# A slice's mean and squares on ScalarE in place of bn_stats on VectorE

## The chip, the cores and the metric

The kernel runs on one core of a Trainium2 chip. The metric is the device time of one execution in microseconds (us). Its engines work side by side, each through its own list of instructions, and wait for each other by semaphores: TensorE (PE in the profile), VectorE (DVE), ScalarE (ACT), GpSimd (POOL) and SyncE (SP), which issues the DMAs. A transfer has a semaphore of its own that tells of its landing.

## The reference, cut to what matters

For a batch of 8 images of 512 channels and 64 x 64 pixels in float32 two layers are computed:

```python
x = x + attention(group_norm(x))     # on 4 x 4 blocks of pixels: 256 queries, keys, values
x = x + block(group_norm(x))         # LayerNorm, a selective scan (Mamba), LayerNorm, projection
```

The group norm takes mean and variance over 16 channels and all pixels of an image:

```python
v = x.reshape(B, 32, C // 32, H, W)
m = mean(v, axis=(2, 3, 4)); s = var(v, axis=(2, 3, 4))
gn = (v - m) / sqrt(s + 1e-5)
```

The attention needs, of the same image, the sums over 4 x 4 blocks and over runs of 16 pixels. So before an image can begin, all of it has been read once, and of every channel the mean, the variance and these two kinds of sums are known. The scan of the second layer, `h = exp(dt*A)*h + (dt*x)*B; y = sum(h*C)`, runs over 4096 pixels for 4 chunks of 128 channels (256 inner channels each) and 16 states, and is most of the work.

## The kernel before, in words

An image is 8 tiles (slices) of 512 pixels; a tile holds 4 items (the chunks of channels, 128 partitions), and an item 16 steps, one for each state. A step s is: ScalarE makes `exp(dt*A)` for two halves (L777, tile DA), VectorE or GpSimd makes the input `dt*x*B` (tile U in RING, L1130 on VectorE for 12 of 16 states, L1447 on GpSimd for 4), VectorE runs two scans (L1150, into H in RING), GpSimd multiplies by C (L1460, into G in RING), and TensorE adds that up in PSUM (YP). U, H and G are rings of 4 steps. DA has one buffer, so the exponential of the next step waits for the scan of this one, half by half.

All engines' lists are written by functions named `window(tile, w)`: one window is the 16 steps of one item, and between the steps stands the rest of the work at fixed places. For tile t the windows are w = 2, 3, 4, 5; w % 4 is called j. In the window of an item the front of the next item is made: TensorE's convolution and projections, ScalarE's copies, Silu (two table loads) and the softplus that gives dt, four operations on GpSimd (dt_first, dt_poly, dt_sum, dt_x), and ScalarE's copy DTP of the product (L847). With j = 3 this front stands one step later (d = 1). `gate` (L1156) on VectorE multiplies the finished item; it waits for TensorE's sum of the last step, which follows GpSimd's last product. The windows j = 0 and j = 1 hold the second LayerNorm and the output projection (`finish`, L1180, four times in j = 1), j = 2 the first LayerNorm of the next tile (L1166, L852 and GpSimd's L1490).

While image b is computed, the statistics of image b + 1 are taken, slice by slice. SyncE loads a slice into XT (`load_stat`), and VectorE works on it in a window with `stat`: `slice_moments` (L1186, four bn_stats over 128x512, into ST), `slice_rows` (L1190, sums over 4 pixels, into S4, which the profile calls S) and `slice_blocks` (L1196 and L1198, the two kinds of sums, into XS and XA), which raises stats_done. There are 8 slices an image: w = 3 of tiles 0 to 5 and w = 5 of tiles 4 and 5. So in the loop over 7 images there are 42 windows of the first kind and 14 of the second; the last image has none. In tile 6, `aggregate` (L1268, bn_aggr) joins the slices' numbers, and the attention of the next image runs between the steps of the tiles 6 and 7 (`coming`). The slices of image 0 are taken at the start, before anything else, with three buffers.

Of the kernel before, what the change touches and what calls it, by code (L numbers as in the profile page):

```python
# [18 lines left out]
P = 128  # L19
NCH = CH // P  # L20
# [5 lines left out]
T = 512  # L26
# [24 lines left out]
def block_ssm_kernel(nc, x, wqkv, bq, bk, bv, norm_g, norm_b, w_in, conv_w, conv_b, w_x, w_dt, dt_b,  # L51
                     a_log, d_param, w_out, w_proj, proj_b, skip, eye, group_mean, out):
    with ExitStack() as ctx:  # L53
# [6 lines left out]
        def sem(name):  # L60
# [44 lines left out]
        ST = sb("ST", [P, NCH, NT, 6])  # L105
# [61 lines left out]
        (s4_ready, stats_done, x_aggr, gmean_ready, gmean_kept, dev_ready, gvar_ready, glog_ready, grstd_ready, gshift_ready,  # L167
# [3 lines left out]
            sem(n) for n in ("s4_ready", "stats_done", "x_aggr", "gmean_ready", "gmean_kept", "dev_ready", "gvar_ready",  # L171
# [45 lines left out]
        def _(sp):  # L217
# [9 lines left out]
            def load_wq(a):  # L227
                sp.wait_ge(stats_done, a * NT + NT)
                load_w(WT, 0, wq_loaded)
# [30 lines left out]
            def load_stat(b, t):  # L260
                sp.wait_ge(stats_done, b * NT + t)
                sp.dma_start(XT, x_slice(b, t)).then_inc(x_stat, 16)
# [85 lines left out]
            for t in range(NT):  # L348
                if t > 2:
                    sp.wait_ge(stats_done, t - 2)  # L350
# [16 lines left out]
            sp.wait_ge(stats_done, NT - 2)  # L367
            load_w(WT, 0, wq_loaded)
            sp.wait_ge(stats_done, NT)
# [399 lines left out]
        def _(act):  # L769
# [114 lines left out]
            def window(tile, w, first=False, front=True, ln1=True, ln2=True, new=False, shifted=False, coming=None, kept=True,  # L884
                       kept_before=True):
# [3 lines left out]
                for s in range(NS):  # L889
# [58 lines left out]

                    if coming is not None:
# [27 lines left out]
                        if j == 0:  # L977
                            if s == 0:
                                value_copy(coming, 0)
                            if s == 10:  # L980
                                value_copy(coming, 1)
                            if s == 14:
                                prob(coming)

# [97 lines left out]

            act.wait_ge(w_loaded, 16 * W_LOADS)
# [12 lines left out]
            with act.Fori(0, BATCH - 1) as b:  # L1096
                for t in range(NT - 2):
                    for w in range(2, 2 + ITEMS):
                        window(b * NT + t, w)
                for w in range(2, 4):  # L1100
                    window(b * NT + (NT - 2), w, coming=b + 1)
                window(b * NT + (NT - 2), 4, coming=b + 1, kept=False)
                window(b * NT + (NT - 2), 5, coming=b + 1, kept=False, kept_before=False)
                window(b * NT + (NT - 1), 2, new=True, coming=b + 1, kept=False, kept_before=False)
                window(b * NT + (NT - 1), 3, shifted=True, kept=False, kept_before=False)
                window(b * NT + (NT - 1), 4, kept_before=False)
                window(b * NT + (NT - 1), 5)
# [10 lines left out]
        def _(dve):  # L1118
# [64 lines left out]
            def slice_moments(t, src):  # L1183

                for k in range(NCH):
                    dve.bn_stats(ST[:, k, bass.ds(t, 1), :].rearrange("p o n -> p (o n)"), src[:, k, :])  # L1186

# [14 lines left out]
            def window(tile, w, stat=None, first=False, front=True, ln1=True, ln2=True, new=False, coming=None):  # L1202
# [4 lines left out]
                for s in range(NS):  # L1207
# [18 lines left out]
                    if stat is not None:  # L1226
                        b, t = stat
                        if s == 3:
                            dve.wait_ge(x_stat, (b * NT + t) * 16 - (NT * 16 - 16))
                            slice_moments(t, XT)  # L1230
                        if s == (9 if j == 3 else 12):
                            slice_rows(XT)
                        if s == (12 if j == 3 else 14):
                            slice_blocks(t, b * NT + t + 1)
# [29 lines left out]
            def aggregate(a):  # L1264
                dve.wait_ge(stats_done, a * NT + NT)
# [80 lines left out]
            def attention():  # L1346
                dve.memset(HS[:, :, :, :], 0.0).then_inc(state_zeroed, 1)
                dve.memset(XN[:, :, 0:HALO], 0.0).then_inc(halo_kept, 1)
                aggregate(0)
# [27 lines left out]

            for t in range(NT):
                dve.wait_ge((x_pro_f, x_pro_e, x_pro_t)[t % 3], t // 3 * 16 + 16)
                src = (XF, XE, XT)[t % 3]  # L1380
                slice_moments(t, src)
                if t > 0:
                    dve.wait_ge(stats_done, t)
# [201 lines left out]
```

## Time and profile before

| | |
|---|---|
| median of 3 runs | 16080.29 us (16077.08 to 16094.26) |
| the profiled execution's own time | 16090.54 us |
| its span, first to last instruction | 16088.7 us |
| mean granted TensorE clock | 0.947 of full speed |
| VectorE busy | 14823.6 us (92%) |
| GpSimd busy | 14788.2 us (92%) |
| TensorE busy | 14186.2 us (88%) |
| ScalarE busy | 11509.9 us (72%) |

Busy time is the sum over an engine's instructions on data; waiting is not in it. A group of instructions in the profile is named by its line, its engine, its operation, and the tiles that it writes and reads (written<-read). A bracket at the end of a timeline row is the time that the engine was idle before the instruction, and what ended it. The 256 windows of 16 steps fill nearly the whole span, so a mean window lasts some 62 us.

### The profile page before, as it was taken

What the parts mean: (1) busy time and instruction counts of PE and PEld (TensorE: products, weight loads), DVE (VectorE), ACT (ScalarE), POOL (GpSimd) and SP (SyncE); (2) the same over time, 40 slices, a digit from 0 to 9 for tenths busy, and PEclk for the clock granted to TensorE, in tenths of its full rate; (3) what the DMA queues carried; (4) which work ended last, traced back from release to release, by engine and by line L of the source; (5) the groups of instructions that cost most, each with busy time, mean ns of one, the idle gap of its engine ahead of it and who ended that gap; (6) DMA issues with size and microseconds to landing.
All of it is one profiled execution on the core that took longest, in us unless ns stands there. A gap on an engine that the chain in (4) does not pass through costs nothing. (4 is left out here: it accounts for less than half of the span.)

```text
span 16088.7 us, 151421 instructions
## 1 busy us (share of the span) xinstructions
PE 14186.2 (88%) x30720; PEld 5741.6 (36%) x30720; DVE 14823.6 (92%) x13024; ACT 11509.9 (72%) x18891; POOL 14788.2 (92%) x6275
## 2 busy tenths in 40 slices
PE   6988989889898898888889888899888898888888
PEld 2333333333333333333333333333333333333333
DVE  6999999999999999999999999999999999999998
ACT  5777767777677767777677776777767777677776
POOL 5999989999899989999899998999989999899998
PEclk8999999999999999999999999999999999999999
DMA  3444444444444444444444444444444444444444
GB/s 131 156 163 163 159 153 162 162 164 153 157 157 160 163 155 158 159 160 169 150 156 162 157 169 149 158 163 161 163 148 161 164 160 166 150 153 164 156 154 139
DMA packets 739082, 2537.63 MB, mean 158 GB/s; under 512 B 77241, under 2 KB 78017, under 8 KB 721729
## 3 DMA queue, kind: packets, MB, share of 16 engines
q1 hardware_dynamic: 738112, 2527.45, 46.1%
q8 instruction: 273, 4.47, 0.1%
q14 instruction: 697, 5.70, 0.1%
HBM read 2376.15 MB, written 150.99 MB: 157 GB/s over the span
## 5 line engine op out<-in xcount | busy, mean ns | idle before, releaser
L1460 POOL TENSOR_TENSOR RING<-RING,CS 128x1024 f32<-128x1024 f32 x4096 | 9597.9, 2363 | 1036.2 <-DVE RING L1150 973.3
L1150 DVE TENSOR_TENSOR_SCAN RING<-DA,HS,RING 128x512 f32<-128x512 f32 x8192 | 9946.1, 1265 | 496.9 <-ACT DA L777 451.1
L388 PE MATMUL YP<-RING,EYE 128*128 128x512 f32 x16384 | 8172.0, 632 | 1400.6 <-POOL RING L1460 1307.3
L777 ACT ACTIVATE DA<-ITEM,AN 128x512 f32<-128x512 f32 x8192 | 5495.8, 684 | 3017.5 <-DVE RING L1150 3001.5
L388 PEld LDWEIGHTS YP<-RING,EYE 128*128 128x128 f32 x16384 | 3126.8, 198 | 5995.0 <-issue 3596.3
L1130 DVE TENSOR_TENSOR RING<-DTP,BS 128x1024 f32<-128x1024 f32 x3072 | 3687.7, 1205 | 129.0 <-ACT DTP L847 117.6
L1447 POOL TENSOR_TENSOR RING<-ITEM,BS 128x1024 f32<-128x1024 f32 x1024 | 2421.3, 2365 | 10.0 <-DMA BS<-bc_rows 0.3
L388 PE MATMUL FL<-XN,WC 128*128 128x512 f32 x4096 | 1913.9, 611 | 9.8 <-ACT XN L866 4.6
L388 PEld LDWEIGHTS FL<-XN,WC 128*128 128x128 f32 x4096 | 821.4, 201 | 1087.4 <-issue 1079.1
L791 ACT ACTIVATE ITEM<-FL,COL 128x512 f32<-128x512 f32 x512 | 348.9, 682 | 1056.8 <-PE FL L388 1056.6
L388 PE MATMUL FL<-LS,WP 128*128 128x512 f32 x2048 | 983.2, 603 | 6.1 <-POOL LS L1482 6.1
L1465 POOL TENSOR_TENSOR ITEM<-ITEM,EX 128x1024 f32<-128x1024 f32 x256 | 606.0, 2367 | 171.7 <-ACT EX L832 171.7
L1156 DVE TENSOR_TENSOR YZ<-ITEM,YP 128x1024 f32<-128x1024 f32 x256 | 310.5, 1213 | 473.2 <-PE YP L388 473.2
L787 ACT ACTIVATE HS<-RING 128x2 f32<-128x2 f32 x3648 | 694.7, 190 | 1.5 <-DVE RING L1150 1.5
L388 PE MATMUL FL<-ROWS,WDT 8*128 8x512 f32 x1024 | 587.7, 654 | 103.6 <-ACT ITEM L809 45.8
L1474 POOL TENSOR_TENSOR ITEM<-ITEM,YZ 128x1024 f32<-128x1024 f32 x256 | 601.6, 2350 | 38.7 <-POOL YZ L1469 3.0
L388 PE MATMUL FL<-LS,MEAN 128*128 128x512 f32 x1024 | 515.3, 628 | 128.7 <-ACT LS L876 128.7
L1469 POOL TENSOR_TENSOR YZ<-YZ,EM 128x1024 f32<-128x1024 f32 x256 | 606.1, 2368 | 0.0
L1478 POOL TENSOR_TENSOR ITEM<-ITEM 128x1024 f32<-128x1024 f32 x256 | 602.3, 2353 | 0.1
L388 PEld LDWEIGHTS FL<-LS,WP 128*128 128x128 f32 x2048 | 388.4, 192 | 525.6 <-issue 523.3
L388 PE MATMUL FL<-XN,WZ 128*128 128x512 f32 x1024 | 491.1, 602 | 20.5 <-ACT ITEM L791 20.5
L388 PE MATMUL FL<-YZ,WO 128*128 128x512 f32 x1024 | 507.7, 618 | 1.3 <-DVE YZ L1156 1.3
(125 smaller groups left out, 10879.3 us busy)
## 6 DMA issues: line engine op xcount, KB each, us to landing
BS<-bc_rows SPq DMA_DIRECT2D x2048, 512.0 KB, 4.9
CS<-bc_rows SPq DMA_DIRECT2D x2048, 512.0 KB, 3.6
XR<-in_x SPq DMA_DIRECT2D x128, 1024.0 KB, 7.6
x_slices<-XR SPq DMA_DIRECT2D x64, 1024.0 KB, 8.3
XR<-x_slices SPq DMA_DIRECT2D x64, 1024.0 KB, 7.6
out<-XR SPq DMA_DIRECT2D x64, 1024.0 KB, 8.1
XR<-in_wqkv SPq DMA_DIRECT2D x24, 1024.0 KB, 7.8
bc_rows<-ROWS SPq DMA_DIRECT2D x256, 64.0 KB, 4.5
```

The lines of the kernel that those rows point to most:

```text
L388: return pe.matmul(*a, **k)
L777: act.activation(DA[:, h, :], DT[:, i % 2, h, :], ACT.Exp, scale=AN[:, h, s:s + 1]).then_inc(dA_ready, 1)
L787: act.activation(HS[:, i % ITEMS, :, s:s + 1], src, ACT.Copy).then_inc(state_kept, 1)
L791: act.activation(XC[:, i % 2, h, :], FL[:, h, :], ACT.Identity, bias=CB[:, h:h + 1]).then_inc(xi_copied, 1)
L1130: dve.tensor_tensor(U[:, slot(n)], DTP[:, :, :], BS[:, s % B_ROWS, :].unsqueeze(1).broadcast_to([P, NH, T]), ALU.mult).then_inc(u_dve, 1)
L1150: dve.tensor_tensor_scan(H[:, slot(n), h, :], DA[:, h, :], U[:, slot(n), h, :], HS[:, i % ITEMS, h, s:s + 1], ALU.mult, ALU.add).then_inc( ...
L1447: pool.tensor_tensor(U[:, slot(n)], DTX[:, :, :], BS[:, s % B_ROWS, :].unsqueeze(1).broadcast_to([P, NH, T]), ALU.mult).then_inc(u_pool, 1)
L1460: pool.tensor_tensor(G[:, slot(n)], H[:, slot(n)], CS[:, s % C_ROWS, :].unsqueeze(1).broadcast_to([P, NH, T]), ALU.mult).then_inc(g_ready, 1)
L1465: pool.tensor_tensor(DT[:, i % 2], DT[:, i % 2], EX[:, :, :], ALU.add).then_inc(dt_begun, 1)
L1469: pool.tensor_tensor(YZ[:, :, :], YZ[:, :, :], EM[:, :, :], ALU.mult).then_inc(poly_ready, 1)
L1474: pool.tensor_tensor(DT[:, i % 2], DT[:, i % 2], YZ[:, :, :], ALU.add).then_inc(dt_ready, 1)
L1478: pool.tensor_tensor(DTX[:, :, :], DT[:, i % 2], XC[:, i % 2], ALU.mult).then_inc(dtx_ready, 1)
```

## The change

VectorE's bn_stats go, in the windows and at the start. In their place ScalarE works on a slice after VectorE's block sums: `slice_means` copies the 32 sums over 16 pixels of each of the four chunks, scaled by 1/512, with the accumulator as output, which gives the mean; `slice_squares` then squares mean minus value over the 512 pixels, with the accumulator giving the sum of squares, and writes the squares over the slice. ST now holds three numbers a slice (count, mean, sum of squares) in place of six; the counts are set once. The row sums move to step 5 (w = 3) or 4 (w = 5), the block sums to step 9, and ScalarE's parts stand behind steps 12, 13 and 14. What used to wait for stats_done, the loads and the aggregation, now waits for slice_squared.

```diff
-        ST = sb("ST", [P, NCH, NT, 6])
+        ST = sb("ST", [P, NCH, NT, 3])
...
             def load_wq(a):
-                sp.wait_ge(stats_done, a * NT + NT)
+                sp.wait_ge(slice_squared, a * NT + NT)
...
             def load_stat(b, t):
-                sp.wait_ge(stats_done, b * NT + t)
+                sp.wait_ge(slice_squared, b * NT + t)
...
+                    if stat is not None:
+                        b, t = stat
+                        if s == 12:
+                            slice_means(t, b * NT + t + 1)
+                        if s == 13:
+                            slice_squares(XT, t, b * NT + t + 1, (0, 1))
+                        if s == 14:
+                            slice_squares(XT, t, b * NT + t + 1, (2, 3))
...
+            def slice_means(t, done):
+                act.wait_ge(stats_done, done)
+                for k in range(NCH):
+                    last = act.activation(S4[:, k, 0:SLICE_COLS], XS[:, k, t, :], ACT.Copy, scale=1.0 / T, accum_out=ST[:, k, t, 1:2])
+                last.then_inc(slice_mean, 1)
+
+            def slice_squares(src, t, done, ks):
+
+                if 0 in ks:
+                    act.wait_ge(slice_mean, done)
+                for k in ks:
+                    last = act.activation(src[:, k, :], src[:, k, :], ACT.Square, bias=ST[:, k, t, 1:2], scale=-1.0,
+                                          accum_out=ST[:, k, t, 2:3])
+                if NCH - 1 in ks:
+                    last.then_inc(slice_squared, 1)
...
+            for t in range(NT):
+                slice_means(t, t + 1)
+                slice_squares((XF, XE, XT)[t % 3], t, t + 1, range(NCH))
             act.wait_ge(w_loaded, 16 * W_LOADS)
...
-            def slice_moments(t, src):
-
-                for k in range(NCH):
-                    dve.bn_stats(ST[:, k, bass.ds(t, 1), :].rearrange("p o n -> p (o n)"), src[:, k, :])
...
                     if stat is not None:
                         b, t = stat
-                        if s == 3:
+                        if s == (5 if j == 3 else 4):
                             dve.wait_ge(x_stat, (b * NT + t) * 16 - (NT * 16 - 16))
-                            slice_moments(t, XT)
-                        if s == (9 if j == 3 else 12):
                             slice_rows(XT)
-                        if s == (12 if j == 3 else 14):
+                        if s == 9:
                             slice_blocks(t, b * NT + t + 1)
...
             def aggregate(a):
-                dve.wait_ge(stats_done, a * NT + NT)
+                dve.wait_ge(slice_squared, a * NT + NT)
...
+            dve.memset(ST[:, :, :, 0], float(T)).then_inc(counts_set, 1)
             for t in range(NT):
                 dve.wait_ge((x_pro_f, x_pro_e, x_pro_t)[t % 3], t // 3 * 16 + 16)
                 src = (XF, XE, XT)[t % 3]
-                slice_moments(t, src)
                 if t > 0:
-                    dve.wait_ge(stats_done, t)
+                    dve.wait_ge(slice_mean, t)
                 slice_rows(src)
                 slice_blocks(t, t + 1)
```

How the instructions stand on VectorE, in the order of its list, in the first window with statistics (tile 0, w = 3). Before, from the gate behind step 3 to the first scan of step 4, with the moments between:

```order
L1156 TENSOR_TENSOR YZ<-ITEM,YP 128x1024
L1229 ISA
L1186 BN_STATS ST<-XR 128x6 x4
L1130 TENSOR_TENSOR RING<-DTP,BS 128x1024
L1144 REGISTER_ALU
L1146 REGISTER_ALU
L1149 REGISTER_ALU
L1150 SCALAR_TENSOR_TENSOR RING<-DA,HS,RING 128x512
```

Of the change, from the last scan of step 5 to the first of step 6, which has no input of VectorE's own ahead of it (lines from 1005 on are higher than before; the scan is L1180):

```order
L1180 SCALAR_TENSOR_TENSOR RING<-DA,HS,RING 128x512
L1254 ISA
L1215 TENSOR_REDUCE S<-XR 128x512
L1172 REGISTER_ALU
L1176 REGISTER_ALU
L1179 REGISTER_ALU
L1180 SCALAR_TENSOR_TENSOR RING<-DA,HS,RING 128x512
```

The moments are gone from behind the gate, and the row sums, with the wait for the slice ahead of them (ISA), stand behind step 5.

Behind step 9 of the same window, up to step 10, before:

```order
L1150 SCALAR_TENSOR_TENSOR RING<-DA,HS,RING 128x512
L1190 TENSOR_REDUCE S<-XR 128x512
L1130 TENSOR_TENSOR RING<-DTP,BS 128x1024
L1142 REGISTER_ALU
L1146 REGISTER_ALU
L1149 REGISTER_ALU
```

And of the change:

```order
L1180 SCALAR_TENSOR_TENSOR RING<-DA,HS,RING 128x512
L1220 REGISTER_ALU
L1221 TENSOR_REDUCE XS<-S 128x4x32
L1223 TENSOR_REDUCE XA<-S 128x128
L1160 TENSOR_TENSOR RING<-DTP,BS 128x1024
```

The block sums have taken the row sums' place there; the row sums now stand four steps ahead.

On ScalarE, behind step 12 of the same window, of the change; before, the exponentials (L777) of step 13 follow the skip term (L871) at once:

```order
L787 ACTIVATE HS<-RING 128x2
L871 ACTIVATE SK<-XN,COL 128x512
L994 ISA
L996 ACTIVATE S,ST<-XS 128x32 x4
L776 REGISTER_ALU
L777 ACTIVATE DA<-ITEM,AN 128x512
L776 REGISTER_ALU
L777 ACTIVATE DA<-ITEM,AN 128x512
L787 ACTIVATE HS<-RING 128x2
L1004 ACTIVATE XR,ST<-XR,ST 128x512 x2
```

The four means stand ahead of the exponentials of step 13 and two of the squares ahead of those of step 14; the other two stand likewise ahead of those of step 15.

## Rows read from the trace of the kernel before

**Rows 1.** The page's busy times, and GpSimd's largest group of instructions.

```profile
PE 14186.2 (88%) x30720; PEld 5741.6 (36%) x30720; DVE 14823.6 (92%) x13024; ACT 11509.9 (72%) x18891; POOL 14788.2 (92%) x6275
...
L1460 POOL TENSOR_TENSOR RING<-RING,CS 128x1024 f32<-128x1024 f32 x4096 | 9597.9, 2363 | 1036.2 <-DVE RING L1150 973.3
```

**Rows 2.** Busy by stretch: a w=3 window of image 2, then the last image's.

```profile
core 0: us, PE busy (x) PEld busy (x) DVE busy (x) ACT busy (x) POOL busy (x), PEclk, DMA share, GB/s
5321.43:5383.29 61.86, 50.27 (x104) 19.42 (x105) 59.28 (x54) 43.71 (x72) 54.36 (x25) 0.94 0.50 172
15263.22:15323.98 60.76, 48.72 (x102) 19.09 (x103) 53.63 (x47) 43.59 (x72) 55.21 (x25) 0.95 0.52 174
```

**Rows 3.** Busy by stretch: w=5 of the last image; the 14 with statistics.

```profile
15382.80:15443.10 60.30, 58.52 (x134) 24.04 (x133) 55.89 (x50) 42.01 (x71) 60.16 (x27) 1.00 0.42 141
...
sum 954.82, PE 919.29 PEld 380.78 DVE 867.69 ACT 586.35 POOL 899.90; mean PE 65.66 PEld 27.20 DVE 61.98 ACT 41.88 POOL 64.28
```

**Rows 4.** Timeline of VectorE in the w=3 window at 5321.43.

```profile
start us, us, engine line op out<-in xcount [idle before <-releaser]
5335.35 2.47 DVE L1186 BATCH_NORM_STATS2 ST<-XR 128x6 f32<-128x512 f32 x4
...
5343.67 4.81 DVE L1150 TENSOR_TENSOR_SCAN RING<-DA,HS,RING 128x512 f32<-128x512 f32 x4 [1.24 <-ACT DA L777]
...
5358.30 2.26 DVE L1190 TENSOR_REDUCE S<-XR 128x512 f32<-128x2048 f32 x1
...
5370.94 0.66 DVE L1196 TENSOR_REDUCE XS<-S 128x128 f32<-128x512 f32 x1
...
5372.45 1.21 DVE L1130 TENSOR_TENSOR RING<-DTP,BS 128x1024 f32<-128x1024 f32 x1
5373.58 7.15 DVE L1150 TENSOR_TENSOR_SCAN RING<-DA,HS,RING 128x512 f32<-128x512 f32 x6
```

**Rows 5.** Timeline of ScalarE in the same window.

```profile
5342.94 1.30 ACT L777 ACTIVATE DA<-ITEM,AN 128x512 f32<-128x512 f32 x2
...
5374.89 0.69 ACT L777 ACTIVATE DA<-ITEM,AN 128x512 f32<-128x512 f32 x1 [3.01 <-DVE RING L1150]
```

**Rows 6.** Timeline of GpSimd in the same window.

```profile
5341.39 2.35 POOL L1460 TENSOR_TENSOR RING<-RING,CS 128x1024 f32<-128x1024 f32 x1 [3.13 <-DVE RING L1150]
...
5364.14 2.36 POOL L1460 TENSOR_TENSOR RING<-RING,CS 128x1024 f32<-128x1024 f32 x1 [3.30 <-DVE RING L1150]
...
5382.98 9.29 POOL L1460 TENSOR_TENSOR RING<-RING,CS 128x1024 f32<-128x1024 f32 x4
```

**Rows 7.** Groups of instructions over the span: aggregation; an activation with the accumulator.

```profile
line engine op names shapes xcount | busy us, mean ns | idle before us <-releasers
L1268 DVE BATCH_NORM_AGGREGATE SM<-ST 128x2 f32<-128x48 f32 x32 | 8.5, 332 | 0.0
...
L1019 ACT ACTIVATE AT<-FL,SM 128x256 f32<-128x256 f32 x16 | 7.4, 470 | 11.5 <-DVE SM L1305 11.5
...
L1019 ACT ACTIVATION_READ_ACCUMULATOR AT<-FL,SM 128x1 f32 x16 | 3.1, 196 | 0.0
```

**Rows 8.** Timeline of GpSimd: a w=5 window (tile 4), and the next.

```profile
5466.82 2.34 POOL L1460 TENSOR_TENSOR RING<-RING,CS 128x1024 f32<-128x1024 f32 x1 [2.24 <-DVE RING L1150]
...
5485.22 2.37 POOL L1460 TENSOR_TENSOR RING<-RING,CS 128x1024 f32<-128x1024 f32 x1 [2.15 <-DVE RING L1150]
...
5529.22 2.36 POOL L1460 TENSOR_TENSOR RING<-RING,CS 128x1024 f32<-128x1024 f32 x1 [0.75 <-DVE RING L1150]
...
5547.14 2.37 POOL L1460 TENSOR_TENSOR RING<-RING,CS 128x1024 f32<-128x1024 f32 x1 [1.64 <-DVE RING L1150]
```

**Rows 9.** Timeline of TensorE in the same w=5 window.

```profile
5468.12 1.12 PE L388 MATMUL FL<-ROWS,WDT 8*128 8x512 f32 x2 [2.50 <-ACT ROWS L804]
```

**Rows 10.** Busy by stretch, 16 us from step 5 of a w=5 window on.

```profile
5465.85:5481.85 16.00, 13.73 (x23) 5.21 (x24) 13.08 (x13) 13.73 (x25) 15.03 (x7) 0.79 0.36 136
...
11439.08:11455.08 16.00, 13.72 (x31) 5.64 (x32) 16.00 (x15) 14.66 (x25) 15.02 (x7) 1.00 0.39 132
```

**Rows 11.** Timeline of VectorE at the start of the program.

```profile
6.49 2.47 DVE L1186 BATCH_NORM_STATS2 ST<-XR 128x6 f32<-128x512 f32 x4 [6.49 <-DMA XR<-in_x]
...
12.70 2.46 DVE L1186 BATCH_NORM_STATS2 ST<-XR 128x6 f32<-128x512 f32 x4
...
60.30 0.36 DVE L1268 BATCH_NORM_AGGREGATE SM<-ST 128x2 f32<-128x48 f32 x1
```

More of the change, by code:

```diff
@@ L165, in block_ssm_kernel @@
                              "yn_ready", "proj_ready", "final_ready"))
-        (s4_ready, stats_done, x_aggr, gmean_ready, gmean_kept, dev_ready, gvar_ready, glog_ready, grstd_ready, gshift_ready,
+        (s4_ready, stats_done, slice_mean, slice_squared, counts_set, x_aggr, gmean_ready, gmean_kept, dev_ready, gvar_ready, glog_ready, grstd_ready, gshift_ready,
          pooled_norm, q_ps, k_ps, v_ps, q_ready, k_ready, v_ready_att, score_ps, max_ready, negmax_ready, prob_exp,
@@ L170, in block_ssm_kernel @@
          moments_ready, state_zeroed, chain, coef_ready, xs_norm) = (
-            sem(n) for n in ("s4_ready", "stats_done", "x_aggr", "gmean_ready", "gmean_kept", "dev_ready", "gvar_ready",
+            sem(n) for n in ("s4_ready", "stats_done", "slice_mean", "slice_squared", "counts_set", "x_aggr", "gmean_ready", "gmean_kept", "dev_ready", "gvar_ready",
                              "glog_ready", "grstd_ready", "gshift_ready", "pooled_norm", "q_ps", "k_ps", "v_ps",
@@ L349, in _ @@
                 if t > 2:
-                    sp.wait_ge(stats_done, t - 2)
+                    sp.wait_ge(slice_squared, t - 2)
                 sp.dma_start((XF, XE, XT)[t % 3], x_slice(0, t)).then_inc((x_pro_f, x_pro_e, x_pro_t)[t % 3], 16)
@@ L366, in _ @@
                                  .broadcast_to([P, TAPS * D_INNER])).then_inc(w_loaded, 16)
-            sp.wait_ge(stats_done, NT - 2)
+            sp.wait_ge(slice_squared, NT - 2)
             load_w(WT, 0, wq_loaded)
-            sp.wait_ge(stats_done, NT)
+            sp.wait_ge(slice_squared, NT)
             load_w(WE, 1, wk_loaded)
@@ L884, in window @@
             def window(tile, w, first=False, front=True, ln1=True, ln2=True, new=False, shifted=False, coming=None, kept=True,
-                       kept_before=True):
+                       kept_before=True, stat=None):
                 j = w % ITEMS
@@ L1096, in _ @@
             with act.Fori(0, BATCH - 1) as b:
-                for t in range(NT - 2):
+                for t in range(4):
                     for w in range(2, 2 + ITEMS):
-                        window(b * NT + t, w)
+                        window(b * NT + t, w, stat=(b + 1, t) if w == 3 else None)
+                for t in range(4, 6):
+                    for w in range(2, 2 + ITEMS):
+                        window(b * NT + t, w, stat=(b + 1, t + t - 4) if w == 3 else (b + 1, t + t - 3) if w == 5 else None)
                 for w in range(2, 4):
@@ L1348, in attention @@
                 dve.memset(XN[:, :, 0:HALO], 0.0).then_inc(halo_kept, 1)
+                dve.wait_ge(counts_set, 1)
                 aggregate(0)
```

## The prediction

> **What bounds the kernel now.** I read the page first, then the wait list of GpSimd, then the timelines of the two kinds of window in which a slice's statistics are made. The page shows two engines close together: VectorE busy 92%, GpSimd 92%, ScalarE 72% [rows 1]. Neither is busy all the time, so each waits for the other somewhere, and what a microsecond of VectorE is worth depends on where it stands. In a window GpSimd makes 16 products of 2.36 us (L1460, [rows 1]) and eight more operations of that size; VectorE makes 32 scans and 12 inputs (L1130). At the end of a window VectorE is several steps ahead and GpSimd works without a pause; only where VectorE comes late does GpSimd lose time, and that time is never regained, since GpSimd's work is the same in every window.
>
> The kernel holds its own control. The last image has no next image to take statistics of, and its windows are else the same. A w=3 window with statistics lasts 61.86 us with VectorE busy for 59.28; without them it lasts 60.76 us with VectorE busy for 53.63 [rows 2]. So some 5.7 us of VectorE work cost 1.1 us. A w=5 window with statistics lasts 68.2 us (the 14 together 954.82), without them 60.30 [rows 3]. The same work is nearly free in one place and costs more than itself in the other. There are 42 windows of the first kind and 14 of the second (seven images, six and two of each).
>
> **Why w=3 hides it.** Follow VectorE in [rows 4]: the four moments stand at 5335.35 for 2.47 us, the input and the scans of step 4 follow, and then, at step 5, VectorE still waits 1.24 us for ScalarE. ScalarE runs the chain of the next item's front there (copies, two table loads, two Silus), and its exponentials for step 5 start at 5342.94 [rows 5], with no idle time ahead of them, so whatever VectorE does before. The moments at step 3 stand under that wait. From step 5, which starts at 5343.67, VectorE has no idle time until step 10, and GpSimd waits for step 10: 3.30 us ahead of its product at 5364.14 [rows 6]. After that product GpSimd runs on to the end of the window. So the stretch that sets the length of a w=3 window is VectorE's from step 5 to step 10. Of the statistics it holds only the row sums (step 9, 2.26 us); the moments stand before it, the block sums after it, at step 12.
>
> **The change, part by part.**
>
> *w=3.* The moments go (2.47 us, [rows 4]), but from under ScalarE's wait, where they cost nothing; step 5 starts when it did, and the 3.13 us that GpSimd waits at 5341.39 [rows 6] shrink without use, since its next product needs step 5. The row sums move from behind step 9 to behind step 5, inside the same stretch. The block sums move from behind step 12, where GpSimd was behind and did not care, to behind step 9, into the stretch: from 5370.94 to 5372.45 they take 1.51 us. Step 10 comes 1.51 us later, GpSimd waits 4.8 us for it in place of 3.30, and the rest of the window shifts. In each of the 42 the stretch has no idle time before, so 42 x 1.51 = **+63 us**. Bounds: 0, if step 5 could start earlier by as much (the 2.47 us allow it, ScalarE's chain does not); at most +2.7 us a window (+113), if TensorE or ScalarE, whose order is tied to these steps, lose 1.2 us more in the stretch. I take 1.51, the measured length of what moves in.
>
> *ScalarE's new work.* For each slice four means over 128x32, four squares over 128x512, and a readout of the accumulator behind each. Nothing before has these shapes together. An accumulating 128x256 takes 470 ns and its readout 196 [rows 7]; two plain 128x512 together 1.29 or 1.30 us [rows 5]. So a pair of squares lies between 1.3 us (readouts hidden) and 1.8 (each readout in full); I take 1.45, since a readout overlaps its neighbours, as the plain ones do. The means: at least the readouts, 0.8 us, at most four times 0.67; I take 1 us. That is some 4 us a slice at steps 12 to 14, where ScalarE has idle time such as the 3.01 us at 5374.89 [rows 5]. Set in order there, the squares make VectorE's scans of steps 14 and 15 up to 0.5 us late, and the block sums that have left step 12 give 1.51 us back. The scans of steps 13 to 15 end at 5380.73 [rows 4], GpSimd's products of them begin at 5382.98 and the last ends some 7 us later [rows 6], so there are at least 2 us and mostly 7 in hand: nothing on the path. If that cover were gone, it would cost up to 0.5 us x 56 = 28 us. VectorE waits for none of it; the loads that now wait for the squares wait for what is done before SyncE comes to them.
>
> *w=5.* Here VectorE is released by the gate product and has no wait at step 5; the moments are in full on the path. GpSimd waits 2.24 us for step 4 and 2.15 us for step 9 [rows 8]. With the moments gone step 4 comes 2.4 us earlier and the first wait falls. But the row sums follow at once, 2.26 us behind step 4, so step 5 gains only 0.2 us. The second wait has another cause as well: TensorE stands idle for 2.50 us until ScalarE has written ROWS [rows 9], and its granted clock then falls to the lower level (1.2 GHz): over the 16 us from step 5 the mean is 0.79 in 12 of the 14 windows and 1.00 in two, of which one is shown [rows 10]; the projection that VectorE adds at step 8 is late by it. After the change ROWS comes 2.4 us earlier, but TensorE's next product needs step 6, behind the row sums: the same 2.5 us of idle time, one product later. I expect the fall to stay in most windows. Then step 9 comes when it did, the block sums behind it put step 10 at +1.5 us for VectorE, and GpSimd, which had two other operations to do, starts that product +0.3 us. From there VectorE has 3.8 us less to do (row sums of step 12 and block sums of step 14 gone), so it ends the window 1.5 - 3.8 = 2.3 us earlier, or 1.9 with some lateness from the squares. The next window takes that up: in tile 4 GpSimd waits 0.75 and 1.64 us there [rows 8], of which some 1.5 to 2 go; in tile 5 the aggregation stands in the next window, on VectorE. I take **-1.7 us a window, 14 x 1.7 = -24 us**. Bounds: +0.3 (nothing passed on; +4), and -3.5 (the clock stays up, both waits fall to some 2 us together and the lead is passed on; -49).
>
> *Start.* Slices come every 6.21 us on VectorE alone [rows 11]. Now row and block sums (3.9 us) and a handover of about 1.1 us for the means make 5.0 us, with the squares beside it: 8 x 1.2 = 9.7 us, of which the last squares (2.9 us) and a table load that used to lie under VectorE's work take some back: **-7 us**, between 0 (the loads don't keep up) and -10.
>
> *Aggregation.* bn_aggr reads 24 numbers in place of 48; 32 of them take 8.5 us [rows 7]: **-3 us**, between 0 and -8.5.
>
> Sum: +63 - 24 - 7 - 3 = **+29 us**. The profiled execution took 16090.5 us with a span of 16088.7; the median of the runs is 16080.3, 0.06% lower, and I put the sum on it: **16109 us**, +0.18%. About 0.2% (32 us) is what a measurement of this kernel can tell from no change; the sum lies just inside.
>
> The Trainium skill (Perfetto Trace Analysis, Optimizing Scalar/DVE Operations) says that where VectorE is saturated, moving work from it to ScalarE may make sense. By that rule the 92% would be the bound and 56 x 2.47 us = 138 us would come off; the w=3 rows disagree, since there 5.7 us of VectorE work cost 1.1 us.
>
> **Rivals.**
> 1. *TensorE keeps its clock in w=5.* For it: with ROWS early, two of 14 windows kept it even with the same idle time. Against it: the idle time only moves. It gives -49 in place of -24: 16084 us.
> 2. *The stretch in w=3 loses more than the block sums.* With the row sums behind step 5, ScalarE writes the first half of dt about 2.2 us later, TensorE idles some 1.8 us there, and if its clock falls as in w=5, the second half and then the exponentials come late. Decides: whether ScalarE's copy of the second half waits for TensorE by more than about 1 us. 42 x 1.2 = 50 us more: 16160 us. Against it: TensorE has a backlog in that stretch before.
> 3. *Ends on the other side: VectorE's busy time is the bound wherever it stands.* All 138 us and the start come off: 15935 us. For it: 92%; against it: the control above.
> 4. *Step 5 of w=3 starts earlier*, because ScalarE's chain is drawn forward with the moments gone: it would need only 1.5 us. Then the +63 vanish: 16046 us. Against it: no idle time stands in that chain that VectorE ends.
>
> That the change does not do what it says is excluded: the moments on 128x512 are gone from VectorE's order.
>
> **How the numbers follow.** My forecast has 0.50, between 16095 and 16130; it straddles the bound of 16112, so half of it counts as no change (0.26) and half as slower (0.24). Rival 1 has 0.17 (0.14 same, 0.03 faster), rival 2 0.20 (slower), rival 3 0.08 and rival 4 0.05 (faster). Together: faster 0.16, same 0.40, slower 0.44. The range goes from rival 4 to rival 2, 16040 to 16160, and leaves out rival 3 and the tail of rival 2. The likeliest case alone: 16095 to 16130.
>
> **What would show it.** w=3: windows of 63.4 us in place of 61.86, GpSimd waiting about 4.8 us ahead of the product of step 10, VectorE waiting about 1.2 us more ahead of step 4 or 5 for ScalarE. w=5: one GpSimd wait, ahead of step 9 or 10, of 2 to 4 us, none ahead of step 4; windows of 65 to 67 us. ScalarE: 256 squares and 256 means, some 250 us more busy, with no longer waits of VectorE at steps 13 to 15. Start: the aggregation some 7 us earlier than 60.3 us. I am wrong if w=3 windows stay at 61.9 us or get shorter, if GpSimd gets a wait at steps 13 to 15, or if w=5 falls below 64 us.

## The result, and the profile after

The changed kernel takes 16131.38 us (median of 9 runs, 16126.83 to 16139.48), the kernel before 16092.75 us in its own 9 runs (its first three are those shown above). The ratio is 1.0026, 95% interval [1.0016, 1.0036]: slower by 0.26%, some 42 us. The forecast was 16109 us, +0.18%, with slower as its likeliest side; the result lies inside its range (16040 to 16160) and just above its likeliest case alone (16095 to 16130). The two profiled executions differ by as much, in span 16130.5 against 16088.7 us: 41.8 us.

The page of the changed kernel, busy times and GpSimd's largest group:

```profile
PE 14213.4 (88%) x30720; PEld 5764.3 (36%) x30720; DVE 14701.1 (91%) x12769; ACT 11736.4 (73%) x19916; POOL 14786.9 (92%) x6275
...
L1484 POOL TENSOR_TENSOR RING<-RING,CS 128x1024 f32<-128x1024 f32 x4096 | 9599.1, 2364 | 1083.6 <-DVE RING L1180 1017.5
```

Against [rows 1], VectorE has 122 us less work, ScalarE 227 us more, GpSimd the same; GpSimd's waits ahead of its products have grown by 47 us.

The prediction measured windows on VectorE, from scan to scan. VectorE's lead over GpSimd varies, so that a gain in one window is given back in the next. From here on a window is measured **at GpSimd**, from the end of its product of step 15 to the end of the next such product. In the busy times by stretch, the first and the sum row of the 42 w=3 windows with statistics, then the sum of the 35 w=2 windows of tiles 1 to 5, then that of the 14 w=5 windows with statistics (columns as in [rows 2]):

```profile
361.13:426.07 64.94, 52.86 (x109) 20.84 (x108) 58.66 (x51) 48.16 (x91) 55.83 (x26) 0.92 0.50 163
...
sum 2730.09, PE 2275.79 PEld 889.68 DVE 2432.49 ACT 2003.91 POOL 2345.77; mean PE 54.19 PEld 21.18 DVE 57.92 ACT 47.71 POOL 55.85
...
sum 2149.93, PE 1832.55 PEld 711.07 DVE 2001.87 ACT 1685.17 POOL 2075.46; mean PE 52.36 PEld 20.32 DVE 57.20 ACT 48.15 POOL 59.30
...
sum 847.22, PE 814.10 PEld 337.88 DVE 815.43 ACT 623.26 POOL 842.13; mean PE 58.15 PEld 24.13 DVE 58.24 ACT 44.52 POOL 60.15
```

The same three sums of the kernel before are 2667.67, 2125.97 and 897.74 us. That gives the account of the 41.8 us:

| part | before | after | difference | forecast |
|---|---|---|---|---|
| 42 w=3 windows | 2667.67 | 2730.09 | +62.4 | +63 |
| 14 w=5 windows | 897.74 | 847.22 | -50.5 | -24 with what follows them |
| 35 w=2 windows, tiles 1 to 5 | 2125.97 | 2149.93 | +24.0 | 0 |
| start, to the first scan | 184.19 | 177.85 | -6.3 | -7 |
| all else (the remainder) | | | +12.2 | -3 |

**w=3.** VectorE of the changed kernel in the window of image 2 that [rows 4] show of before: the row sums behind step 5, then the scans of step 6, the block sums behind step 9, and step 15.

```profile
5357.58 2.46 DVE L1180 TENSOR_TENSOR_SCAN RING<-DA,HS,RING 128x512 f32<-128x512 f32 x2 [2.45 <-ACT DA L777]
5359.95 2.26 DVE L1215 TENSOR_REDUCE S<-XR 128x512 f32<-128x2048 f32 x1
5362.13 2.44 DVE L1180 TENSOR_TENSOR_SCAN RING<-DA,HS,RING 128x512 f32<-128x512 f32 x2
...
5374.41 0.66 DVE L1221 TENSOR_REDUCE XS<-S 128x128 f32<-128x512 f32 x1
5374.98 1.02 DVE L1223 TENSOR_REDUCE XA<-S 128x128 f32<-128x512 f32 x1
5375.93 1.20 DVE L1160 TENSOR_TENSOR RING<-DTP,BS 128x1024 f32<-128x1024 f32 x1
...
5392.82 2.46 DVE L1180 TENSOR_TENSOR_SCAN RING<-DA,HS,RING 128x512 f32<-128x512 f32 x2 [0.52 <-ACT DA L777]
```

GpSimd in the same window:

```profile
5364.65 2.35 POOL L1484 TENSOR_TENSOR RING<-RING,CS 128x1024 f32<-128x1024 f32 x1 [2.19 <-DVE RING L1180]
...
5379.58 2.35 POOL L1484 TENSOR_TENSOR RING<-RING,CS 128x1024 f32<-128x1024 f32 x1 [2.64 <-DVE RING L1180]
```

From step 5 to step 10 VectorE again has no idle time, and the block sums stand in it with 5375.93 - 5374.41 = 1.52 us. GpSimd waits 2.19 us behind the row sums and 2.64 ahead of step 10, together 4.83; before it was the 3.30 us of [rows 6] alone. The 2.45 us that VectorE waits for ScalarE ahead of step 5, 1.24 in [rows 4], are where part of the moments' time has gone.

**w=5.** TensorE in a w=5 window (tile 4, image 2), and busy by stretch the 16 us from step 5 on:

```profile
5485.17 1.12 PE L388 MATMUL FL<-ROWS,WDT 8*128 8x512 f32 x2 [2.18 <-ACT ITEM L809]
...
5480.67:5496.67 16.00, 13.82 (x32) 5.68 (x32) 16.00 (x17) 13.80 (x22) 16.00 (x7) 1.00 0.43 154
```

TensorE still stands idle, 2.18 us in place of 2.50 and one product later, as forecast [rows 9]; but the granted clock stays at its upper level, 1.00 where [rows 10] had 0.79. In this trace it does so behind that idle time (1.94 us once, else 2.18) in all 14. GpSimd waits for neither step 4 nor step 9 in this window, where [rows 8] had 2.24 and 2.15 us.

**w=2, which the prediction did not look at.** TensorE in two w=2 windows of tile 3, of image 1 and of image 2, and the busy times of the 6 us from the wait on:

```profile
3052.84 1.12 PE L388 MATMUL FL<-ROWS,WDT 8*128 8x512 f32 x2 [0.77 <-ACT ITEM L809]
3054.09 3.20 PE L388 MATMUL FL<-LV,MEAN 128*128 128x512 f32 x4
...
5052.56 1.12 PE L388 MATMUL FL<-ROWS,WDT 8*128 8x512 f32 x2 [0.65 <-ACT ITEM L809]
5053.82 1.98 PE L388 MATMUL FL<-LV,MEAN 128*128 128x512 f32 x4
...
3052.80:3058.80 6.00, 5.83 (x9) 2.33 (x10) 6.00 (x7) 5.47 (x10) 6.00 (x4) 0.72 0.51 165
5052.50:5058.50 6.00, 5.80 (x13) 2.49 (x14) 6.00 (x7) 5.47 (x11) 6.00 (x4) 1.00 0.48 160
```

Both wait for ScalarE, 0.77 and 0.65 us; the window of tile 3 of image 3 waits 0.77 us and its clock stays up, so the small difference is not what decides. In the first the granted clock then falls to the lower level: four products take 3.20 us where the second needs 1.98. GpSimd then waits 2.34 us for VectorE in the first window, and it takes 61.79 us; the second takes 60.21. Of the 35 windows 26 show the fall and take 61.7 us or more, the other 9 take at most 60.6. In the kernel before 3 show it; 7 others (tile 5, behind the long w=5) were long without it.

**Start and ScalarE.** VectorE at the start, and the groups of the new work over the span:

```profile
11.40 2.29 DVE L1215 TENSOR_REDUCE S<-XR 128x512 f32<-128x2048 f32 x1 [1.10 <-ACT S L996]
...
16.41 2.29 DVE L1215 TENSOR_REDUCE S<-XR 128x512 f32<-128x2048 f32 x1 [1.09 <-ACT S L996]
...
L1291 DVE BATCH_NORM_AGGREGATE SM<-ST 128x2 f32<-128x24 f32 x32 | 5.1, 217 | 0.0
...
L1004 ACT ACTIVATE XR<-XR,ST 128x512 f32<-128x512 f32 x256 | 180.8, 707 | 0.3
...
L996 ACT ACTIVATE S<-XS 128x32 f32<-128x32 f32 x256 | 54.5, 214 | 17.9 <-DVE XA L1223 17.9
```

Slices come every 5.01 us at the start, against 6.21 [rows 11] (only the fourth waits 2.95 us for its load); the aggregation takes 3.4 us less over the span [rows 7].

### The profile page after: what moved, and what is told of

It is laid out like the page before. It is cut to its first block and busy times, and to the rows that moved or that the text cites. A ratio compares the mean times of both kernels' runs of the same rounds, so it can differ in the third digit from the quotient of the medians.

```text
span 16130.5 us, 152255 instructions
## 1 busy us (share of the span) xinstructions
PE 14213.4 (88%) x30720; PEld 5764.3 (36%) x30720; DVE 14701.1 (91%) x12769; ACT 11736.4 (73%) x19916; POOL 14786.9 (92%) x6275
## 5 line engine op out<-in xcount | busy, mean ns | idle before, releaser
L1180 DVE TENSOR_TENSOR_SCAN RING<-DA,HS,RING 128x512 f32<-128x512 f32 x8192 | 9948.8, 1263 | 606.2 <-ACT DA L777 537.0
L777 ACT ACTIVATE DA<-ITEM,AN 128x512 f32<-128x512 f32 x8192 | 5486.2, 684 | 2888.3 <-DVE RING L1180 2865.1
L388 PE MATMUL FL<-LS,MEAN 128*128 128x512 f32 x1024 | 560.7, 676 | 128.6 <-ACT LS L876 128.6
```

Of the source, the lines that this page charges most:

```text
L388: return pe.matmul(*a, **k)
L777: act.activation(DA[:, h, :], DT[:, i % 2, h, :], ACT.Exp, scale=AN[:, h, s:s + 1]).then_inc(dA_ready, 1)
L1180: dve.tensor_tensor_scan(H[:, slot(n), h, :], DA[:, h, :], U[:, slot(n), h, :], HS[:, i % ITEMS, h, s:s + 1], ALU.mult, ALU.add).then_inc( ...
```

## The experiments

Ratios are to the kernel before, run beside them. The sums are those of the account above, at GpSimd in the profiled execution; "long" is the number of the 35 w=2 windows that took over 61 us. In the kernel before 3 of its 10 show the fall of the clock behind the wait; in all others every long one does, and no other.

| kernel | ratio, 95% interval | 42 w=3 | 35 w=2 (long) | 14 w=5 |
|---|---|---|---|---|
| before | 1 | 2667.67 | 2125.97 (10) | 897.74 |
| after | 1.0026 [1.0016, 1.0036] | 2730.09 | 2149.93 (26) | 847.22 |
| blocks12 | 0.9993 [0.9983, 1.0002] | 2673.19 | 2117.77 (5) | 886.30 |
| pos_only | 1.0084 [1.0067, 1.0101] | 2732.37 | 2157.88 (31) | 913.90 |
| w5_late | 1.0042 [1.0028, 1.0056] | 2736.57 | 2161.95 (31) | 844.31 |
| no_act | 1.0025 [1.0015, 1.0036] | 2728.66 | 2155.37 (30) | 843.91 |
| rows3_blocks12 | 0.9955 [0.9938, 0.9971] | 2581.88 | 2145.51 (23) | 876.83 |
| rows3_blocks4 | 0.9954 [0.9937, 0.9971] | 2576.26 | 2152.19 (27) | 879.58 |
| fill_w2 | 1.0022 [1.0012, 1.0031] | 2757.11 | 2109.65 (0) | 871.87 |
| best_fill | 0.9929 [0.9913, 0.9946] | 2601.42 | 2110.03 (0) | 862.16 |
| blocks12 a second time | one run | 2671.94 | 2128.36 (12) | 868.60 |
| after a second time | one run | 2731.32 | 2157.27 (31) | 849.77 |

**blocks12: the block sums of w=3 alone put back.**

```diff
...
-                        if s == 9:
+                        if s == (12 if j == 3 else 9):
                             slice_blocks(t, b * NT + t + 1)
```

The lines left out, here and in the kernels below that move the block sums to step 12, put ScalarE's parts behind them, as the expectation says.

> The changed kernel with the block sums of the w=3 windows alone put back behind step 12 (means at ScalarE's step 14, squares at 14 and 15); the row sums stay behind step 5. Theory (VectorE's stretch from step 5 to step 10 sets the w=3 window, and the block sums in it cost their 1.51 us): the 42 windows, measured at GpSimd from the end of one product of step 15 to the next, go back from 64.91 to 63.4 us, 64 us in all; 16131 becomes 16067, give or take 40 us, because TensorE's clock in the w=2 windows (60.24 or 61.76 us) may fall more or less often than it did. Rival (the row sums behind step 5, or the new work of ScalarE, cost the time): the windows stay at 64.9 and the kernel at 16131.

The 42 windows return to 63.65 us in the mean (63.39 in the median), and the kernel to that of before. The theory holds: 57 of the 62 us of w=3 are the block sums' place. Two things came with it that the expectation left open in size: in w=2 the clock fell in 5 windows in place of 26, and the w=5 windows, in whose own program nothing was changed, took 39 us more than in the changed kernel. TensorE in two of those w=5 windows, at the same place, behind the same idle time:

```profile
3461.91 1.12 PE L388 MATMUL FL<-ROWS,WDT 8*128 8x512 f32 x2 [2.17 <-ACT ITEM L809]
...
5451.48 2.02 PE L388 MATMUL FL<-ROWS,WDT 8*128 8x512 f32 x2 [2.18 <-ACT ITEM L809]
```

The second is at the lower clock: its window takes 65.04 us, the first's 61.79. That the first takes 61.79, and not the 60.3 of the changed kernel, has another reason, which is also TensorE's clock. Busy by stretch, the last 10 us ahead of a w=5 window (tile 4, image 2): of the second execution of blocks12, whose window takes 61.82 us, then of the changed kernel, whose window takes 60.50:

```profile
5418.52:5428.52 10.00, 9.20 (x18) 4.02 (x19) 9.21 (x9) 6.88 (x13) 10.00 (x6) 0.83 0.37 121
```

```profile
5454.33:5464.33 10.00, 9.20 (x22) 4.02 (x23) 9.21 (x9) 6.87 (x13) 10.00 (x5) 1.00 0.35 118
```

Behind the first of these stretches VectorE waits 3.77 us for TensorE ahead of its gate, behind the second 2.15. There are thus two stretches of low clock, one ahead of the window (0.83) and one behind the idle time. They sort the w=5 windows of the changed kernel and of the variants that keep its w=5 program: with neither, 60.2 to 61.1 us; the first alone, 61.8; the second alone, 63.3 to 63.4; both, 64.9 to 65.1. That holds in all but 2 of the 112 windows (14 in each of eight executions).

**pos_only: the kernel before, with only the places changed.**

```diff
-                        if s == (9 if j == 3 else 12):
+                        if s == (5 if j == 3 else 4):
                             slice_rows(XT)
-                        if s == (12 if j == 3 else 14):
+                        if s == 9:
                             slice_blocks(t, b * NT + t + 1)
```

> The kernel before with its moments on VectorE kept, and only the places changed as the change does (row sums behind step 5 in w=3 and behind step 4 in w=5, block sums behind step 9 in both). Theory of the stretch: w=3 windows at GpSimd 64.9 us in place of 63.38 although ScalarE has no new work, +63 us; w=5 windows: moments and row sums now both stand ahead of step 5, so if it was the moments' going that freed them they stay at 64 us or get longer; 16093 becomes 16155 to 16200. Rival (ScalarE's work made w=3 longer): w=3 stays at 63.4. Second rival (the place of the row sums alone kept TensorE's clock up in w=5): w=5 at GpSimd falls from 64.6 to about 62.5 us, 14 x 2 = 28 us less than the first.

w=3 grows by 64.7 us without any new work of ScalarE, so the first rival is out. w=5 grows by 16 us, and the clock falls in all 14 windows: moving the row sums alone does not free them, which excludes the second. The kernel took 16211 us, more than the 16155 to 16200 expected: the w=2 windows are 32 us longer (31 falls in place of 3), which the expectation did not count.

**w5_late: row and block sums of w=5 behind steps 11 and 12.**

```diff
...
-                        if s == (5 if j == 3 else 4):
+                        if s == (5 if j == 3 else 11):
                             dve.wait_ge(x_stat, (b * NT + t) * 16 - (NT * 16 - 16))
                             slice_rows(XT)
-                        if s == 9:
+                        if s == (9 if j == 3 else 12):
                             slice_blocks(t, b * NT + t + 1)
```

> The changed kernel with the sums of the w=5 windows alone put late: row sums behind step 11, block sums behind step 12, means at ScalarE's step 14, squares at 14 and 15. Theory (the moments' going freed the w=5 windows): they stay at 60.3 us at GpSimd and the kernel at 16131, give or take 30. Rival (the row sums behind step 4 are what keeps TensorE's clock up, since TensorE's idle time ahead of ROWS then falls elsewhere): the clock falls again behind that idle time and the 14 windows grow by some 2.1 us each, 30 us: 16160.

w=5 stays at 60.3 us: with the moments gone, the row sums' place is free there. With the sums later, the idle time of 2.18 us ahead of TensorE's product is gone too, so these windows cannot show what the clock does behind it. The ratio is 0.0016 above that of the changed kernel, and the span 19 us: 12 us in w=2 (5 more falls) and 6 us in w=3.

**no_act: without the means and squares.**

```diff
-            for t in range(NT):
-                slice_means(t, t + 1)
-                slice_squares((XF, XE, XT)[t % 3], t, t + 1, range(NCH))
...
-                        if s == 12:
-                            slice_means(t, b * NT + t + 1)
```

> The changed kernel without ScalarE's part: means and squares are left out (the statistics hold a constant), all else stands where the change put it. Theory (ScalarE's new work lies under other work): the windows of the loop stay as they are, w=3 at 64.9 us at GpSimd and w=5 at 60.3; only the start gets shorter, by at most 8 us; 16123 to 16131, give or take 30 for TensorE's clock in w=2. Rival (the 4 us of a slice cost something on the path): w=3 windows get shorter by 0.5 to 1.5 us each, 20 to 60 us.

What waited for ScalarE's part waits for stats_done in this kernel. The loop's sums stay within 6 us and the ratio is that of the changed kernel; the rival's 20 to 60 us in w=3 do not come (-1.4 us). ScalarE's new work costs nothing that shows in the loop.

**rows3_blocks12 and rows3_blocks4: both sums out of the stretch in w=3.**

```diff
...
-                        if s == (5 if j == 3 else 4):
+                        if s == (3 if j == 3 else 4):
                             dve.wait_ge(x_stat, (b * NT + t) * 16 - (NT * 16 - 16))
                             slice_rows(XT)
-                        if s == 9:
+                        if s == (12 if j == 3 else 9):
                             slice_blocks(t, b * NT + t + 1)
```

The second has `4 if j == 3` in the last condition.

> The changed kernel with both sums of the w=3 windows taken out of VectorE's stretch from step 5 to step 10: the row sums behind step 3, where the moments stood before, the block sums behind step 12 (means at ScalarE's step 14, squares at 14 and 15). Theory: the row sums lie under VectorE's wait for ScalarE as the moments did, and the windows become those of the last image, which have no statistics: 61.4 us at GpSimd in place of 64.91, 42 x 3.5 = 147 us; 16131 becomes 15984, from 15950 to 16025 by how often TensorE's clock falls in the w=2 and w=5 windows. Rival (the row sums cost their 2.26 us wherever they stand ahead of step 10): 63.4 us and 16066, as with the block sums alone put back.

> The same with the block sums behind step 4 in place of step 12, ahead of the stretch (means and squares at ScalarE's steps 12 to 14 as in the change). Row and block sums take 3.8 us, and VectorE's waits ahead of step 5 hold 3.7 us (1.24, and 2.47 left by the moments). Theory: they fit but for 0.1 us, w=3 at GpSimd 61.4 to 61.6 us, as with the block sums behind step 12. Rival (the block sums' wait for the row sums, or the later step 4, reaches step 5): 62.5 to 63 us, 45 to 65 us more than that.

VectorE in a w=3 window of the first, row sums and step 5:

```profile
4560.39 2.28 DVE L1215 TENSOR_REDUCE S<-XR 128x512 f32<-128x2048 f32 x1
...
4569.48 4.81 DVE L1180 TENSOR_TENSOR_SCAN RING<-DA,HS,RING 128x512 f32<-128x512 f32 x4 [2.20 <-ACT DA L777]
```

The wait for ScalarE ahead of step 5 is still 2.20 us, so the row sums cost nothing there: the median window is 61.19 us, 3.7 less than in the changed kernel, and the 42 are 148 us shorter. With the block sums behind step 4 it is the same (61.21). The rivals are out. The ratio is 0.9955: the statistics in w=3 now cost nothing, for the last image's w=3 windows, which have none, take 61.4 us or more. The clock decided the rest: 23 falls in w=2, and w=5 30 us above the changed kernel.

**fill_w2: half a state's sum ahead of TensorE's wait in w=2.**

`hs` names the halves that a call of `state_sum` adds up.

```diff
...
                         if s == 6 + d:
+                            if j == 2:
+                                state_sum(tile, n - 2, hs=(0,))
                             dt_proj(tile, w + 1, 1)
...
                     if s > 1:
-                        state_sum(tile, n - 2, first=first and s == 2)
+                        state_sum(tile, n - 2, first=first and s == 2, hs=(1,) if front and j == 2 and s == 6 + d else range(NH))
```

> The changed kernel with one thing moved on TensorE in the w=2 windows: the first half of the state's sum of step 4 (0.86 us, its product done by then) is issued ahead of the second projection of dt in place of behind it, so that TensorE works through the 0.77 us in which it waited for ScalarE. Theory (the fall of the granted clock behind this idle time makes a w=2 window 61.75 us in place of 60.24): all w=2 windows of tiles 1 to 5 take 60.3, 26 x 1.5 = 39 us off: 16091. Rival (the fall comes from something else in the window): 20 or more of the 35 still take 61.75, and the kernel stays at 16131.

TensorE at this place in the w=2 window of tile 3, image 1, without a wait:

```profile
3057.01 1.12 PE L388 MATMUL FL<-ROWS,WDT 8*128 8x512 f32 x2
3058.25 1.98 PE L388 MATMUL FL<-LV,MEAN 128*128 128x512 f32 x4
```

No window of the 35 falls, and they are 40 us shorter: the fall behind that idle time was the price. But the kernel is no faster than the changed one (1.0022), against the 16091 us expected. What was won comes back in the next windows, w=3 +27 us and w=5 +25 us. Busy by stretch, the last 3 us ahead of two w=3 windows of this kernel (image 1, tiles 3 and 5), of which the first takes 66.11 us and the second 64.90:

```profile
3094.68:3097.68 3.00, 3.00 (x6) 1.17 (x5) 3.00 (x4) 1.13 (x3) 3.00 (x3) 0.66 0.89 285
3586.77:3589.77 3.00, 2.66 (x7) 1.07 (x7) 3.00 (x4) 1.17 (x3) 3.00 (x3) 1.00 0.87 281
```

At the end of a w=2 window TensorE waits for GpSimd anyhow and its clock is low for a while. Where it is still low in the last 3 us (0.66), TensorE comes late into w=3: its convolutions begin 0.76 us behind the start of the first of these windows, 0.44 us ahead of it in the same window of the changed kernel, which takes 64.91 us. This sorts all 504 w=3 windows of the twelve executions: at 1.00 they agree within 0.1 us in a kernel, at 0.7 or less they take at least 1.0 us more. The changed kernel has 3 such windows, this one 27. In w=5 the two stretches shown under blocks12 are back: 6 windows with the one ahead, 6 with the fall behind the idle time. Why they move when w=2 gets shorter is open.

**best_fill: rows3_blocks12 with TensorE's waits filled in w=2 and w=5.** In w=5 the whole sum goes ahead: `hs` is `(0, 1)` for j == 1, and the later call falls away.

> Both together: row sums of w=3 behind step 3 and block sums behind step 12, and TensorE's idle time filled in w=2 (first half of a state's sum ahead of the second projection of dt) and in w=5 (the whole of it, 1.72 us of an idle time of 2.18). Theory (the clock's falls behind these two idle times are what is left in the loop): w=3 61.4, w=2 60.3, w=5 60.3 us at GpSimd, 15930 to 15960. Rival (TensorE falls anyhow, or the projection that now comes later sets the end): w=2 at 61.75 or w=5 at 62 and more, no better than the first kernel of this group.

0.9929, the best of all: no w=2 window falls, and none of w=5 behind the filled idle time. It is at 15976 us, not at 15930 to 15960, because the clock is low ahead of the windows: 27 of the 42 w=3 windows, those with 0.7 or less in the last 3 us ahead, take 62.3 us or more in place of 61.2, and 12 of the 14 w=5 windows, those with 0.83 in the last 10 us ahead, 61.7 to 61.8 in place of 60.3.

**blocks12 and the changed kernel a second time.**

> The first kernel (block sums of w=3 behind step 12) a second time, unchanged. In its first trace TensorE's clock stayed high in 5 of the 35 w=2 windows' favour of none, that is, 30 of 35 took 60.2 to 60.5 us, and the 14 w=5 windows took 60.2 (4 times), 61.8 (4) or 65.0 us (6 or more). Theory (the program alone decides which windows fall): the same windows take the same times, within 0.1 us. Rival (something that differs from execution to execution, such as the moment at which a window begins, decides): other windows fall, and the total moves with their number by tens of us, as the spread of its ten times from 16044 to 16081 suggests.

> The changed kernel a second time, unchanged. In its first trace 26 of the 35 w=2 windows of tiles 1 to 5 took 61.7 us or more and the w=5 windows 60.3 to 61.8. Theory (the program alone decides): the same 26 windows. Rival (as above): others, but again most of the w=2 windows and few of the w=5 windows, since in its nine times the kernel stayed between 16127 and 16139.

The expectation miscounted the first trace of blocks12: of its 14 w=5 windows 8 took 65 us, 3 took 61.8 and 3 took 60.2 to 60.4. In the second execution of the same program 1 took 65 us and 13 took 61.8; in w=2 12 windows were long in place of 5. In the changed kernel 31 fell in place of 26, and two w=5 windows fell that had not. So the program alone does not decide which windows fall. Whether the execution or the chip makes the difference is not shown, since blocks12 ran on another chip the second time; its ten times on one chip spread from 16044 to 16081 us. That the program sets how likely a fall is fits the counts but is not shown either, with two executions each. The w=3 sums, by contrast, repeat within 2 us.

## Why the prediction was right, and where its steps were not

**The sign and the w=3 term were right, for the reason given.** +63 was forecast, +62.4 measured; between windows with the clock up ahead of them it is 64.91 against 63.38 us, 1.53 each, as the block sums' row (1.52). pos_only makes it without ScalarE's work, and blocks12 takes most of it away by putting the block sums back. What sets these windows is VectorE's stretch from step 5 to step 10; the 2.47 us removed stood outside it, the 1.52 us moved in stood inside. The forecast's 4.8 us of GpSimd's wait came, but in two parts, since the row sums make step 6 late first. The 63.4 us named for a window of the changed kernel, counted on VectorE, were too little: there it is 64.25 in the mean. In tiles 1 to 5 it is 63.4 to 63.7 in 7 of the 9 windows behind a w=2 window without the fall, and 64.4 or more behind all 26 with it; at GpSimd the difference is the forecast one.

**The w=5 term was mis-sized: -24 forecast, -50.5 measured.** The step that failed is "I expect the fall to stay in most windows". The idle time moved as described, but the clock did not fall behind it in any of the 14 windows of this trace. The prediction's own sign came with it: w=5, counted on VectorE as there, went from 68.20 to 61.65 us, below the 64 named as wrong and the 65 to 67 expected. In the kernel before the two windows without the fall take 62.6 us where ten with it take 64.5 to 64.8, so 12 falls are some 25 us, by estimate: about as much as the forecast is off. A second part was not thought of: before, the clock was low in the last 10 us ahead of 12 of the 14 windows, now ahead of one, and at 1.5 us a window (63.1 without it, 64.6 with it, both with the fall, before) that is some 17 us. Some 9 us are left for the moments' going by itself, so the larger part of -50.5 is the clock. Rival 1 had nearly the size (-49) and too small a chance.

That the w=5 program alone does not decide the fall is shown by blocks12, with the same w=5 program and 8 windows of 14 that take 65 us, and one in its second execution; in the second execution of the changed kernel two fell. So that none fell here was partly luck. Where the fall does stay, the working of the prediction holds: the four of these that are in tile 4 take 65.0 us, 0.3 more than those with the fall before (64.7), as "+0.3" said, and three of the w=2 windows behind them take 60.4 us in place of 61.9, as "1.5 to 2 go" said; in the fourth the clock falls.

**A term was missing: +24 in w=2.** The prediction looked for TensorE's clock in w=5 alone. 23 more falls at 1.5 us are 35 us, less some 11 us that the tile-5 windows gained because w=5 no longer left VectorE late; that gain is the "next window takes that up" of the prediction. fill_w2 shows that without the idle time of 0.77 us there is no fall at this place. How many windows fall behind it differs: 3 before, 5 and 12 in the two executions of blocks12, 23 to 31 in the other kernels that keep the idle time. The place of the block sums in w=3 does not decide it alone, since rows3_blocks12 has them behind step 12 as blocks12 does and 23 falls. Why the number differs is open.

**Rivals.** 2 (TensorE's clock in w=3 itself, +50) did not come: the windows hold at 64.9. 3 (VectorE's busy time is the bound) and 4 (step 5 comes earlier) are out by the same rows. **ScalarE** was sized rightly: step 15 is 0.52 us late, as "up to 0.5" said, and no_act finds nothing on the path. The start gave 6.3 of 7 us. The aggregation's own instructions take 3.4 us less, where 3 were forecast, but that can't be told from the remainder of +12.2. Of that, w=4 windows of 58.72 in place of 58.55 us (in the median) are half (42 of them, 6.4 us). The seven w=2 windows of tile 6, which follow w=5 of tile 5 and hold the aggregation, are 11.0 us longer, and 9.3 us come back in w=3 of tile 6 and w=2 of tile 7; why was not followed.

So two terms of opposite sign were off, by -26 and +24, and the remainder by +15; that the sum of +29 came near the 41.8 was partly luck.

## What to carry to other kernels

Work that leaves a busy engine is worth what it costs at its place: here 122 us less on VectorE made the kernel slower, because other work moved into the stretch that GpSimd waits for. Find that stretch by its lack of idle time and its waiter, and put nothing into it: with the sums on either side of it the same change is faster by 0.45%. Windows should be measured on the engine that loses time, not on the one that is ahead.

## What the hardware showed unexpectedly

TensorE's granted clock fell from the upper to the lower level behind an idle time of 0.67 to 0.77 us in 26 of 35 windows of the changed kernel, but behind 0.75 to 0.78 us in only 3 of 28 of the kernel before (its w=2 windows of tiles 1 to 4). It stayed up behind 1.94 to 2.18 us in 14 of 14; behind the same 2.18 us it fell at once in 8 of 14 windows of blocks12, and 1 of 14 showed that length when it ran again. The length of the idle time in a row thus does not tell whether the clock falls. The Trainium skill (TensorE: Matmul & The Clock Gate, What's actually happening) says that the monitor behind it runs freely and does not start anew with a kernel; the two executions of one program that differ agree with that, but no run here shows it by itself. What a stretch of low clock costs depends on where it stands: a w=3 window takes at least 1.0 us more when the clock is still low in the last 3 us ahead of it, and nothing more when it is up again by then. Filling away the falls in w=2 won 40 us there, and low stretches at other places lost 52 in w=3 and w=5.
